# Selective scan in four directions: where the other directions' sum is added to a chunk's output

### What is the reference?

```python
def step(hst, inp):
    u, d, Bc, Cc = inp
    hst = hst * jnp.exp(d[..., None] * A) + (d * u)[..., None] * Bc[:, :, None, :]
    return (hst, jnp.einsum('bkdn,bkn->bkd', hst, Cc))
...
_, ys = lax.scan(step, h0, (u_t, dt_t, B_t, C_t))
out_y = ys.transpose(1, 2, 3, 0) + Ds[None, :, :, None] * xs
inv_y = jnp.flip(out_y[:, 2:4], -1)
wh_y = out_y[:, 1].reshape(Bb, DIN, Ww, Hh).transpose(0, 1, 3, 2).reshape(Bb, DIN, L)
invwh_y = inv_y[:, 1].reshape(Bb, DIN, Ww, Hh).transpose(0, 1, 3, 2).reshape(Bb, DIN, L)
yv = out_y[:, 0] + inv_y[:, 0] + wh_y + invwh_y
```

### What was edited?

In three of the four directions TensorE adds the loaded earlier sum to the bank by a matmul with the identity as weights, in f32, after the seventh pair's products; VectorE's add is gone, and ScalarE copies the bank out in all four directions. SyncE loads the earlier sum one pair sooner.

```diff
+    BEFORE_LAST = PAIRS - 2
...
-                        if p == 6 and x.turn_no:
+                        if p == 5 and x.turn_no:
                             load_prev(x)
...
+                    if p == BEFORE_LAST and x.turn_no:
+                        wait(pe, f"yprev_loaded{x.slot}", 16 * (x.half - LCH // 2))
+                        last = pe.matmul(py[:, :], ident[:, :], ybuf[:, x.slot, :], start=False, stop=False,
+                                         skip_group_check=True)
                     last.then_inc(s["sum_done"], 1)
...
-                        if p == LAG - 1 and before.there and before.turn_no == 0:
+                        if p == LAG - 1 and before.there:
                             keep_y(before)
...
                 chunks(act, body)
+                keep_y(END)
...
-                def add_y(x):
-                    wait(dve, "sum_done", PAIRS * (x.g + 1))
-                    wait(dve, f"yprev_loaded{x.slot}", 16 * (x.half - LCH // 2))
-                    dve.tensor_tensor(ybuf[:, x.slot, :], ybuf[:, x.slot, :], py[:, :], ALU.add)\
-                        .then_inc(s["y_ready"], 1)
...
-                        if p == LAG - 1 and before.there and before.turn_no:
-                            add_y(before)
...
-                add_y(END)
```

### Where does the old version spend its time?

One profiled execution on the slowest core, in us unless ns is written; L12 is line 12 of the kernel. 1 busy time (PEld: TensorE's weight loads), 2 busy tenths in 40 slices (PEclk: granted clock), 3 DMA queues, 4 the chain that ended last, 5 costly groups with the idle time before them and its releaser, 6 DMA issues. The chain is left out here.

```text
span 38805.8 us, 602997 instructions
## 1 busy us (share of the span) xinstructions
PE 27030.3 (70%) x136872; PEld 18080.6 (47%) x136872; DVE 34078.0 (88%) x32704; ACT 26073.4 (67%) x62722; POOL 29853.2 (77%) x17748
## 2 busy tenths in 40 slices
PE   4477776677767777677766777677776777766666
PEld 3345553455535455355543555445553445534443
DVE  2289996999969999699996999879996999969999
ACT  0068885688838888388874888658885688845554
POOL 6659994799929999299983999659994799936665
PEclk7688888898878988789888898888988898888777
DMA  3346664566645666356554566546664566634444
GB/s 108 90 153 193 196 198 130 181 195 196 198 120 190 196 197 199 118 191 196 197 185 130 192 196 197 165 148 193 197 198 133 179 195 197 198 116 154 160 161 155
DMA packets 3067279, 6684.20 MB, mean 172 GB/s; under 512 B 645626, under 2 KB 1424348, under 8 KB 3058532
## 3 DMA queue, kind: packets, MB, share of 16 engines
q1 hardware_dynamic: 2624228, 5467.96, 42.8%
q0 software_dynamic: 442368, 1208.55, 10.9%
HBM read 6049.07 MB, written 625.80 MB: 172 GB/s over the span
## 5 line engine op out<-in xcount | busy, mean ns | idle before, releaser
L1391 POOL TENSOR_TENSOR f_hc<-f_hs,f_hc 128x1024 f32<-128x1024 f32 x8192 | 19688.8, 2403 | 1886.4 <-DVE f_hs L1317 1771.5
L1317 DVE TENSOR_TENSOR_SCAN f_hs<-f_da,f_hs,f_pb 128x512 f32<-128x512 f32 x15872 | 19750.4, 1268 | 0.0
L1219 ACT ACTIVATE f_da<-f_dt,aneg 128x512 f32<-128x512 f32 x16384 | 10923.5, 714 | 5069.6 <-DVE f_hs L1317 5034.0
L1078 PE MATMUL f_pb<-f_parts,sel 96*128 96x512 bf16 x16384 | 6724.9, 426 | 8108.3 <-DVE f_hs L1317 7969.4
L1334 DVE TENSOR_TENSOR f_pb<-f_pb,f_dtu 128x1024 f32<-128x1024 f32 x8192 | 9912.0, 1210 | 432.4 <-PE f_pb L1078 431.7
L1379 POOL DMA_INDIRECT f_g<-table,f_now x8064 | 8463.9, 1050 | 2280.4 <-issue 1177.5
L1089 PE MATMUL f_py<-ident,f_hc 128*128 128x128 f32 x65536 | 9914.2, 302 | 237.3 <-DVE f_ybuf L1324 206.0
L1089 PEld LDWEIGHTS f_py<-ident,f_hc 128*128 128x128 f32 x65536 | 8840.7, 157 | 1314.9 <-issue 647.3
L1238 ACT ACTIVATE f_g<-f_g,f_wrow 128x64 f32<-128x64 f32 x32256 | 8383.4, 334 | 0.0
L1078 PEld LDWEIGHTS f_pb<-f_parts,sel 96*128 96x128 bf16 x16384 | 1617.8, 101 | 12123.2 <-DVE f_hs L1317 11715.6
L1115 PE MATMUL f_pcv<-f_smp,f_wc 128*64 128x128 f32 x16128 | 3062.7, 341 | 30.9 <-ACT f_smp L1246 30.4
(11 more groups left out here) (152 smaller groups left out, 20676.4 us busy)
## 6 DMA issues: line engine op xcount, KB each, us to landing
f_hc<-crows SPq DMA_DIRECT2D x8192, 512.0 KB, 4.0
ysum<-f_ybuf SPq DMA_DIRECT2D x1024, 256.0 KB, 4.0
f_ybuf<-ysum SPq DMA_DIRECT2D x768, 256.0 KB, 4.2
f_g<-table,f_now POOLq DMA_INDIRECT x8064
table<-a_rows SPq DMA_DIRECT2D x32, 2112.0 KB, 15.5
gatebuf<-e_gate SPq DMA_DIRECT2D x256, 256.0 KB, 2.1
g_sm<-ysum SPq DMA_DIRECT2D x256, 256.0 KB, 2.8
g_gate<-gatebuf SPq DMA_DIRECT2D x256, 256.0 KB, 4.2
```

Of the source, the lines that this page charges most:

```text
L1078: last = pe.matmul(pb[:, 2 * (p % 2) + j, :], sel[:, n:n + 1].to_broadcast([96, P]), parts[:, x.slot, :], start=True, stop=True)
L1219: act.activation(da[:, n % 4, :], dt[:, x.slot, :], ACT.Exp, scale=keep["aneg"][:, x.k * DST + n:x.k * DST + n + 1])\
L1317: dve.tensor_tensor_scan(turn(hs[:, n, :], x), turn(da[:, at, :], x), turn(pb[:, at, :], x), 0.0 if begins else hs[:, n, last_col:last_col ...
L1391: pool.tensor_tensor(hc[:, p, :], hs[:, 2 * p:2 * p + 2, :].rearrange("p a b -> p (a b)"), hc[:, p, :], ALU.mult).then_inc(s["hc_ready"], 1)
```

### What were the times without the change?

| what | value |
|---|---|
| median of 3 runs | 38809.18 us (38808.26 to 38811.77) |
| profiled execution | 38807.59 us, span 38805.8 us |
| PE / weight load | busy 70% / 47% |
| VectorE (DVE) | busy 88% |
| ScalarE (ACT) | busy 67% |
| GpSimd (POOL) | busy 77% |
| TensorE's mean granted clock | 0.849 of full |

### Did it help?

The kernel now needs 0.89% less time.

The changed kernel takes 38467.93 us (38456.33 to 38472.18, 4 runs), the kernel before, measured beside it, 38810.47 us: 342.5 us less, a ratio of 0.9911, 95% interval 0.9896 to 0.9926. The profiled execution has a span of 38469.1 us, 336.7 us less than before.

What follows compares the result with a forecast made beforehand. The prediction took VectorE to bound the scans, with POOL nearly as full: 316 us from chunks with gathers plus 58 us from the last image made 374, cut to 360 for the matmul, giving 38450 us, range 38320 to 38630.

Steps and rivals of the forecast that it cites:

- VectorE sets the pace in the scans: Scan stage: VectorE, busy 790.15 of 800 us, sets the pace; the change takes a 0.663 us add from each of 768 chunks.
- PE has room for the matmul: Scan stage: PE, busy 588.29 of 800 us, takes one 512-column f32 matmul; most of it should vanish in idle time.
- The 14 us that the prediction took off its sum for the matmul: Whole kernel: the summed gain of 374 us was cut to 360 us for PE's extra matmul.
- The feared delay of VectorE's multiply: Scan chunks: the matmul delays VectorE's broadcast rows by 0.7 us at the low clock; about 38900 us, chance of slower 0.04.
- The rival: Scan chunks: the matmul's delay of the broadcast rows outweighs the add's worth; about 38900 us, chance of slower 0.04.
- What a chunk gains with gathers: Later three directions, images with gathers: 0.47 us a chunk, 672 chunks, 316 us, read from first direction against second.
- The loss in the images with gathers: Images with gathers: a chunk gains 0.47 us, less than the 0.663 us add, because POOL comes close.
- POOL's nearness: Scan stage with gathers: POOL, busy 753.05 of 800 us, comes close and holds the gain to 0.47 us a chunk.
- The earlier load of the sum: Scan chunks of three directions: the load of the earlier sum starts one pair sooner and should land in time.

### Why was the prediction right, and where a term of it was off?

**VectorE sets the pace in the scans: right, and the main cause.** The kernel went from 38810 to 38468 us because VectorE has one instruction less in 768 chunks: the add, which held VectorE for 0.58 us of each. When VectorE was given a copy of the bank in the add's place (0.665 us instead of 0.667 us) and TensorE kept its new matmul, the kernel took 38798 us against 38801 us for the kernel before: no gain at all. With ScalarE's copy and without the matmul, which leaves the earlier directions out of the sum, it took 38464 us: the full gain.

**PE has room for the matmul: right; its size was wrong.** The prediction took 0.60 us for a matmul of 512 columns in f32, from two records of 0.60 us together that it read as two matmuls of 256 columns. They were one: each f32 matmul leaves two records (1536 for the 768 new ones), and 512 columns took 1.05 us. The error cost nothing, as taking the matmul away changed the time by 4 us. The matmul vanishes in PE's waits for VectorE's scans, 7244 us in the changed kernel's page. The 14 us that the prediction took off its sum for the matmul had no counterpart of that size.

**The feared delay of VectorE's multiply: small, and only in the last image; elsewhere that wait shrank.** The rival had the matmul delay the broadcast rows by 0.7 us a chunk. Over the kernel VectorE's wait for them fell from 432.4 to 379.1 us; it was 371.8 us with the matmul taken out, and came back to 431.7 us when VectorE copied. In the last image there was no such wait before; with the matmul there are ten, 4.6 us in sum, and without it none. PE's wait for the emptied bank, 206.0 us before, is gone from the page of the changed kernel.

**What a chunk gains with gathers: 0.47 us forecast, 0.43 us measured; without them 0.6 forecast, 0.53 measured.** In sum 374 us before the 14 us taken off for the matmul, against 337 us in the profile. The forecast per chunk came from the first direction, which had ScalarE's copy and no add already, against the second. Its window of the first direction, 7200 to 8100 us, ran into the second, whose adds start at 8015.6 us; over 31 chunks of each the second image has 30.31 and 30.68 us, 0.37 apart and not 0.47. And the model fits one direction alone. The mean chunk of each direction in the seven images with gathers, in us:

| direction, in order | before | changed | gain |
|---|---|---|---|
| first | 30.30 | 30.29 | 0.01 |
| second | 30.70 | 30.38 | 0.32 |
| third | 30.69 | 30.04 | 0.65 |
| fourth | 30.29 | 30.02 | 0.27 |

The second direction came down nearly to the first, as the forecast had it. The fourth took no longer than the first with its add still in, and gained all the same; the third gained most, since there VectorE's waits for PE's rows fell from 0.82 to 0.59 us a chunk. That 0.47 came close to the mean of the three is in part luck. What the first direction did show rightly is the loss: in the second image `f_dt`, which starts a chunk's step sizes on VectorE, took 0.997 us there on average before the change, against 0.66 us undisturbed.

**The loss in the images with gathers: named rightly as POOL, and this is how it works.** Removing the add shifted VectorE against POOL, which is busy 753 of 800 us. `f_dt` is an instruction with both inputs in SBUF. Of its 1024 calls 259 started while POOL multiplied before the change, and 520 after it. Those took 1.11 and 1.21 us on average, all others 0.67 us in both kernels, which accounts for the whole growth of 168 us. With VectorE's copy in the add's place it was 273 calls again. Why the add's absence moves just this start into the multiply, no run shows. Such an `f_dt` lasts until the multiply is over and its own work is done; all 520 ended 0.55 to 0.63 us behind the multiply, as here:

```profile
8103.98 2.36 POOL L1388 TENSOR_TENSOR f_hc<-f_hs,f_hc 128x1024 f32<-128x1024 f32 x1
...
8105.78 1.11 DVE L1307 TENSOR_TENSOR f_dt<-f_relu,f_soft 128x512 f32<-128x512 f32 x1
```

POOL's multiply ends at 8106.34, and `f_dt` at 8106.89, 0.55 us later. Where it starts between two of POOL's multiplies it takes 0.66 us, and POOL's gather is the one that gets longer, 1.60 us instead of 0.98:

```profile
8136.42 1.60 POOL L1376 DMA_INDIRECT f_g<-table,f_now  x1 [0.16 <-issue]
8136.50 0.66 DVE L1307 TENSOR_TENSOR f_dt<-f_relu,f_soft 128x512 f32<-128x512 f32 x1
```

With the gathers moved off POOL, POOL waits for each scan and starts just behind `f_dt`; then POOL's multiply is the one that waits, 2.74 us instead of 2.37, and it has time for that:

```profile
8113.71 0.66 DVE L1317 TENSOR_TENSOR f_dt<-f_relu,f_soft 128x512 f32<-128x512 f32 x1
...
8113.86 2.74 POOL L1396 TENSOR_TENSOR f_hc<-f_hs,f_hc 128x1024 f32<-128x1024 f32 x1 [1.11 <-DVE f_hs L1333]
```

The Trainium skill, page "SBUF — State Buffer", section "Who interferes with whom", says that a VectorE instruction with two SBUF inputs contends with a GpSimd instruction that reads SBUF, that one with at most one SBUF input, outside the two-port modes, does not, and that the order of issue decides which of them is blocked. The trace agrees on the first two: `f_dt` lasts 0.66, 1.11 or 1.79 us, and the add that was removed, with one input in PSUM, started within a POOL multiply in 425 of its 768 calls and never took more than 0.671 us there. On the order it agrees for POOL's multiply: the 520 that were running when `f_dt` started took 2.35 to 2.39 us, as undisturbed ones do, and those that started behind it up to 2.74 us in the rows above. For POOL's gather it does not: in the changed kernel 280 calls of `f_dt` started within a gather, none took more than 0.68 us, and it was the gather, though first, that got longer, up to 1.69 us. So the change took away an instruction that was never held up and left the ones that are.

The amounts, from start to start in the trace, for a chunk of the three later directions in the images with gathers: 0.58 us for the add's slot, 0.09 us less waiting for PE's rows and 0.03 us less in scans and multiplies, against 0.26 us more in `f_dt` and 0.02 us more in `f_dtu`, the other such instruction. That makes 0.42 us, which is what these chunks lost; spreading the whole difference over the chunks gives 0.43. The add's own wait gives nothing: 44.6 us of it went, and 42 us came back as another wait behind each image. With plain loads in place of the gathers the same change saved 559 us instead of 342 us. The prediction had treated POOL's nearness as a small cut from the add's worth; it is the sum of a gain in waits and a larger loss to collisions.

**The earlier load of the sum: right.** Over the whole kernel PE waited 16.0 us for it in front of the matmul.

### What carries over to other kernels?

Where one engine is full, price a change by the slot it frees there, start to start, and price the new work elsewhere only after looking for that engine's idle time: here a matmul of 1.05 us a chunk on PE cost next to nothing, and 0.58 us of VectorE was worth 0.43 to 0.53. If a stage of the same kernel already runs in the form that the change brings, compare its time per chunk with its neighbour's, but with all of them and over whole stages: here one pair gave the total within 20 us, while the three directions gained 0.32, 0.65 and 0.27 us a chunk. When VectorE and POOL are both nearly full, expect a part of what is freed to come back as longer VectorE instructions with two SBUF inputs, and look at their duration, not at idle time, as blocked time is counted as busy.

### What did the runs show of the hardware that was not expected?

- An f32 matmul leaves two records, and they overlap: 128x512 in f32 left two of 0.59 us whose starts lay 0.43 us apart, and covered 1.05 us on average. A transpose of 128x128 in f32 leaves one, 0.27 us long, and eight in a row took 1.04 us. So neither the mean duration nor count times duration is the cost; the time covered is.
- `f_dt`, with two SBUF inputs on VectorE, lasted beyond the end of the POOL multiply in which it started (520 of 520 calls of the changed kernel), and was not held up by a POOL gather in which it started (280 of 280, at most 0.68 us); there the gather gets longer, 1.60 us in place of 0.98 in the rows above.
- VectorE takes the same time to copy 128x512 f32 from PSUM to SBUF (0.665 us) as to add it to a tile in SBUF (0.667 us); ScalarE's copy took 0.597 us.
- Moving 8064 gathers off POOL, 8464 us of its busy time, made the kernel before only 121 us faster, of which `f_dt` alone is 124 us (798.8 to 674.9). POOL at 94% was no limit by its load; it counted through the moments in which it held VectorE up. For the changed kernel the same edit was worth 346 us between the medians and 324 us between the profiled executions, 290 of them in `f_dt` (966.4 to 676.3).
